# A graph layer with routed experts: the bias addition moved to another stage, the row factor to another engine

### Which function is being tuned?

```python
xn = _layernorm(x)
# graph attention: sums over the edges of a node, then a bias
attn = ex / jnp.maximum(denom[dst], 1e-10)
gnn  = segment_sum(h_src * attn[..., None], dst).reshape(n, 256) + bias
# mixing: h = xn + linear_attention(rmsnorm(xn, w_norm1)); rmsnorm's row factor r2 = rsqrt(mean(h*h) + eps)
mix  = h + w_norm2 * (h * r2)
x = x + gnn + mix
x = x + ffn(_layernorm(x))        # top 2 of 8 experts, chosen by a gate
```

### Which lines change?

The bias additions on GpSimd are gone, and with them the GpSimd program of the summing stage and the semaphore that ordered it. The bias is loaded in the node stage and added there by VectorE to the shared sums, one addition for each of the seven parts. The row factor is made by the scalar engine as one activation (copy with a scale for each partition and a bias of 1.0), put between its weight copy of a group and its copies of finished sums.

```diff
@@ sum_messages
-        @block.gpsimd
-        def _(pool):
-            pool.wait_ge(setup_in, 32)
-
-            def add_bias(t, s, i):
-                pool.wait_ge(hx_in[s], 32 * (i + 1))
-                nc.gpsimd.tensor_tensor(x2[:, s, :], x2[:, s, :], rows_sb[:, 0, :], ALU.add).then_inc(x2_ready, 1)
-
-            pipeline(pool, NN, [(0, add_bias)])
...
-            def scale_weights(t, s, i):
-                if again(t, 2):
-                    dve.wait_ge(scaled, t - 1)
-                V.tensor_scalar(factor[:, s, :], rows_sb[:, 1, :], r2[:, bass.ds(t, 1)], 1.0, ALU.mult, ALU.add
-                                ).then_inc(factor_ready, 1)
...
             def add_rows(t, s, i):
                 dve.wait_ge(scaled, t + 1)
-                dve.wait_ge(x2_ready, t + 1)
                 V.tensor_tensor(y[:, s, :], y[:, s, :], x2[:, s, :], ALU.add).then_inc(y_ready, 1)
-            dve.wait_ge(setup_in, 32)
-            pipeline(dve, NQ, [(1, mix_tile(scale_weights), NM), (0, onehots), (1, mix_tile(scale_rows), NM),
+            pipeline(dve, NQ, [(0, onehots), (1, mix_tile(scale_rows), NM),
                                (0, weigh), (1, mix_tile(add_rows), NM)], R)
...
+            def scale_weights(t, s, i):
+                if again(t, 2):
+                    act.wait_ge(scaled, t - 1)
+                nc.scalar.activation(factor[:, s, :], norm2[:], ACT.Copy, bias=1.0, scale=r2[:, bass.ds(t, 1)]
+                                     ).then_inc(factor_ready, 1)
...
-            pipeline(act, NQ, [(0, copy_weights), (1, place_last)], R)
+            act.wait_ge(setup_in, 16)
+            pipeline(act, NQ, [(0, copy_weights), (0, mix_tile(scale_weights), NM), (1, place_last)], R)
@@ finish_and_route
             load(0)
+            sp.dma_start(bias_rows[:], bias.rearrange("(o d) -> o d", o=1).broadcast_to([P, D])).then_inc(bias_in, 16)
...
                 done(V.tensor_tensor(shared[:].rearrange("p t (h d) -> p t h d", h=HEADS), sums[:, :, :, 0:HD],
                                      rec[:].unsqueeze(3).broadcast_to([P, PART, HEADS, HD]), ALU.mult))
+                dve.wait_ge(bias_in, 16)
+                done(V.tensor_tensor(shared[:], shared[:], bias_rows[:].unsqueeze(1).broadcast_to([P, PART, D]), ALU.add))
                 dve.wait_ge(y_in[n % 2], 16 * (n // 2 + 1))
```

More of the change, by code:

```diff
@@ L1255, with sum_messages @@
 NN = NT - 1
-def sum_messages(nc, c, mtab, dl, bank_plan, alpha, acc, x, bias, w_norm2, r2, ytab):
+def sum_messages(nc, c, mtab, dl, bank_plan, alpha, acc, x, w_norm2, r2, ytab):
     with ExitStack() as ctx:
@@ L1275, in sum_messages @@
         blank = sb("blank", [P, HX + P], BF16)
-        rows_sb = sb("rows_in", [P, 2, D])
+        norm2 = sb("norm2", [P, D])
         x2, h, y = sb("x2", [P, 2, D]), sb("h3", [P, 2, D]), sb("y", [P, 2, D])
@@ L1282, in sum_messages @@
         y_out = [sem(f"y_out{s}") for s in range(2)]
-        x2_ready, factor_ready, scaled, y_ready = (
-            sem("x2_ready"), sem("mix_factor_ready"), sem("mix_scaled"), sem("y_ready"))
+        factor_ready, scaled, y_ready = sem("mix_factor_ready"), sem("mix_scaled"), sem("y_ready")
         block = ctx.enter_context(nc.Block())
@@ L1291, in _ @@
             sp.dma_start(plan[:], bank_plan).then_inc(plan_in, 16)
-            for j, row in enumerate((bias, w_norm2)):
-                sp.dma_start(rows_sb[:, j, :], row.rearrange("(o d) -> o d", o=1).broadcast_to([P, D])
-                             ).then_inc(setup_in, 16)
+            sp.dma_start(norm2[:], w_norm2.rearrange("(o d) -> o d", o=1).broadcast_to([P, D])).then_inc(setup_in, 16)
             def load_rows(q, s, i):
@@ L1446, with finish_and_route @@
 assert PARTS * PART == NN
-def finish_and_route(nc, c, acc, ytab, out, gate_w, gate_b, w1t, w1, w1_in, w2t, w2, w2_in, xs, expert_row, row_of_tile):
+def finish_and_route(nc, c, acc, ytab, bias, out, gate_w, gate_b, w1t, w1, w1_in, w2t, w2, w2_in, xs, expert_row, row_of_tile):
     with ExitStack() as ctx:
@@ L1453, in finish_and_route @@
         sem = semaphores(nc, ctx)
-        gw, gb = sb("gw", [P, KC, EXPERTS]), sb("gb", [P, EXPERTS])
+        gw, gb, bias_rows = sb("gw", [P, KC, EXPERTS]), sb("gb", [P, EXPERTS]), sb("bias_rows", [P, D])
         late = EXPERTS - 2
@@ L1483, in finish_and_route @@
             "p (t e) -> p t e", e=EXPERTS)
+        bias_in = sem("bias7_in")
         consts_in, numbered, iota_ready = sem("gate_in"), sem("nodes_numbered"), sem("route_iota")
@@ L2000, in build @@
             softmax_numerators(nc, c, cut, cuts_within, alpha, big[:, 0:RL], big[:, RL:2 * RL], ss)
-            sum_messages(nc, c, mtab, dl, bank_plan, alpha, acc, io["x"], io["gnn_bias"], io["w_norm2"], ss, ytab)
+            sum_messages(nc, c, mtab, dl, bank_plan, alpha, acc, io["x"], io["w_norm2"], ss, ytab)
         with (nc.sbuf_tensor("w2", [P, EXPERTS, HIC, D], F32) as w2, nc.semaphore("w1_in") as w1_in,
@@ L2004, in build @@
               nc.sbuf_tensor("row_of_tile", [1, MT], I32) as row_of_tile):
-            finish_and_route(nc, c, acc, ytab, io["out"], io["gate_w"], io["gate_b"], io["w1t"], w1, w1_in,
+            finish_and_route(nc, c, acc, ytab, io["gnn_bias"], io["out"], io["gate_w"], io["gate_b"], io["w1t"], w1, w1_in,
                              io["w2t"], w2, w2_in, xs, expert_row, row_of_tile)
```

### What does the profiler show before the change?

The page is one execution under the profiler, slowest core; times in us unless marked ns, Lnnn a source line. Parts: engine busy times, 40 slices in busy tenths (PEclk is TensorE's granted clock), DMA queues, the critical chain, the costliest instruction groups (busy, mean ns, idle before and its releaser), DMA issues. The chain is left out here.

```text
span 3018.8 us, 48382 instructions
## 1 busy us (share of the span) xinstructions
PE 2343.4 (78%) x10497; PEld 1680.6 (56%) x10498; DVE 1965.8 (65%) x4281; ACT 894.5 (30%) x1962; POOL 1257.8 (42%) x1190
## 2 busy tenths in 40 slices
PE   2789476677677777651899999843399999999997
PEld 2456355555455555431666666543276767677775
DVE  6455688788698888758999898686134343434333
ACT  5345233333234333341333333310011111111111
POOL 4177577777777777720211111047212121211111
PEclk9999788889799889965999999955699999999999
DMA  6789688888998888840788888578222222222221
GB/s 169 247 263 316 214 280 275 270 267 286 279 293 273 280 276 268 246 81 33 263 278 273 274 277 277 183 243 289 63 33 35 32 34 33 34 34 34 34 32 25
DMA packets 259299, 558.05 MB, mean 185 GB/s; under 512 B 44094, under 2 KB 178283, under 8 KB 230810
## 3 DMA queue, kind: packets, MB, share of 16 engines
q1 hardware_dynamic: 178746, 287.09, 29.6%
q0 software_dynamic: 63600, 149.18, 20.5%
q10 hardware_dynamic: 16880, 121.02, 10.3%
HBM read 359.91 MB, written 197.20 MB: 185 GB/s over the span
## 5 line engine op out<-in xcount | busy, mean ns | idle before, releaser
L532 POOL DMA_INDIRECT msg<-htab,big x880 | 854.6, 971 | 354.4 <-issue 265.6
L975 PE MATMUL banks<-big,onehotT 128*128 x1760 | 539.8, 435 | 109.5 <-DVE eprod L1073 109.3
L1388 PE MATMUL banks<-msg,onehot 128*128 128x264 f32 x1760 | 463.9, 395 | 0.0
L1823 POOL DMA_INDIRECT out<-big,node x105 | 163.2, 1554 | 708.8 <-DVE big L1928 701.6
L975 PEld LDWEIGHTS banks<-big,onehotT 128*128 128x128 f32 x1760 | 341.5, 215 | 181.3 <-issue 131.8
L1073 DVE TENSOR_TENSOR eprod<-banks,enc 128x528 f32<-128x528 f32 x440 | 304.3, 705 | 176.8 <-PE banks L975 96.5
L1010 ACT ACTIVATE enc<-banks 128x528 f32<-128x528 f32 x440 | 267.9, 609 | 465.4 <-PE banks L969 322.3
L1876 PE MATMUL banks<-w,big 128*128 x1680 | 381.5, 380 | 2.4 <-DVE big L1919 2.4
L1854 PE MATMUL banks<-big 128*128 x840 | 380.6, 596 | 0.4 <-issue 0.2
L1876 PEld LDWEIGHTS banks<-w,big 128*128 128x128 f32 x1680 | 320.3, 191 | 90.9 <-issue 52.4
L1388 PEld LDWEIGHTS banks<-msg,onehot 128*128 128x128 f32 x1760 | 300.7, 190 | 69.2 <-issue 0.6
(11 more groups left out here) (322 smaller groups left out, 2632.6 us busy)
## 6 DMA issues: line engine op xcount, KB each, us to landing
mtab<-msg ACTq DMA_DIRECT2D x110, 1056.0 KB, 5.7
msg<-mtab SPq DMA_DIRECT2D x110, 1056.0 KB, 6.0
dl_all<-dlrows SPq DMA_DIRECT2D x110, 256.0 KB, 5.5
msg<-htab,big POOLq DMA_INDIRECT x880, 4.5
big<-xs SPq DMA_DIRECT2D x105, 132.5 KB, 2.1
big<-in_w1t SPq DMA_DIRECT2D x8, 1024.0 KB, 10.6
w<-in_w2t SPq DMA_DIRECT2D x8, 1024.0 KB, 12.4
att_cols<-attr_parts SPq DMA_DIRECT2D x330, 24.0 KB
```

The source lines that it names most:

```text
L532: nc.gpsimd.indirect_dma_start(msg[:, slot, k, :], None, htab, bass.IndirectOffsetOnAxis(ap=src[:, q * QUAD + k // 2, k % 2:k % 2 + 1], ax ...
L975: last = nc.tensor.matmul(hdst_ps[b][:, e, :], onehotT[:, s % 2, 2 * k + e, :], hrows[:, bass.ds(blk[k], 1), :].rearrange("p o n -> p (o n)"),
L1388: last = nc.tensor.matmul(bank(mine[k]), onehot[:, s, 2 * k + e, :], msg[:, s, 2 * k + e, :], start=False, stop=(e == 1), skip_group_check ...
```

### What were the times without the change?

| | |
|---|---|
| measured time | 3031.86 us, median of 3 runs (3028.79 to 3033.51) |
| the profiled execution | 3020.57 us, span 3018.8 us |
| TensorE busy | 2343.4 us, 78% |
| VectorE busy | 1965.8 us, 65% |
| ScalarE busy | 894.5 us, 30% |
| GpSimd busy | 1257.8 us, 42% |
| GpSimd's bias additions, 49 | 74.2 us, 1514 ns each |
| summing, 1480 to 1880 us: busy share | TensorE 93%, VectorE 90%, ScalarE 38%, GpSimd 14% |
| node stage, 1970 to 2090 us | TensorE at half clock (0.50) |

### What was predicted before the run?

TensorE was taken as the busy engine of the summing stage, its idle time mostly ending on the scalar engine. Terms of -3, +5 and +4 us summed to +6, giving 3037 us, range 3023 to 3052.

### What happened to the run time?

About level: a run takes 0.42% more time than it did.

The changed kernel took 3045.92 us (median of 5 runs, 3040.17 to 3046.26) against 3032.94 us for the kernel before in the same 5 rounds: ratio 1.0042, 95% interval [1.0027, 1.0056], slower by 13.0 us, or by 8 to 17 us by the interval.

What follows compares the result with a forecast made beforehand.

Steps and rivals of the forecast that it cites:

- the sum of +6: Whole kernel: -3 us for relief, +5 for factor operations, +4 for node-stage additions, giving 3037 us.
- the three terms: Summing stage: -3 us from relieving VectorE and GpSimd, +5 from scalar-engine factors; node stage: +4 from VectorE's bias additions.
- The node stage: Seven bias additions on VectorE, 14.2 us in full, partly absorbed or beside scatters, counted as 4 us.
- The first half: Node stage: three additions, 6.1 us, precede the first scatter; the 4.0 us wait for rows can absorb some.
- The second half: Node stage: the other four additions lie beside GpSimd's 98 scatters, which wait almost only for their own issue.
- VectorE's and GpSimd's relief: Summing stage: removing GpSimd's additions and VectorE's row factor buys little, counted as 3 us, at most 9.
- The bound of 9 us: Summing stage: 4.64 us a group with node-row work, 4.55 without; 0.09 us over 98 groups caps the gain.
- The factor on the scalar engine: Summing stage: 49 factor operations before the place copies TensorE awaits, 18.6 us in full, counted as 5 us.
- the nearest row: Summing stage: the scalar engine's copy of 128x264, 379 ns, taken as the duration of one factor operation.
- the plan reads: Summing stage: reading the plan from memory precedes the place copies; part of the factors' 18.6 us falls beside it.

### Why was the forecast right, and which of its terms were not?

**The main cause is the seven bias additions in the node stage.** They lengthened that stage from 207.0 to 215.2 us. With the bias moved alone it was 214.5 us and the kernel 0.26% slower; with the changed kernel's seven additions left out it was 207.6 us, and the kernel within 0.2% of the one before (ratio 1.0009, interval 1.0000 to 1.0019).

**Direction and range held** (3037 us forecast, 3023 to 3052; 3045.92 measured; the sum of +6 on 3031.86 is 3037.9). But the three terms were sized as -3, +5 and +4 us, and came out near -1, +6.9 and +8.2, which makes +14. A gain of 5.5 us that the forecast did not know of brings this back to about the 8.5 us by which the two stages grew. So the mechanism of the loss was named in part, and the nearness of the sum is in part luck.

**The node stage was put at +4 us; it is +8.2.** The forecast was that three of the seven additions stand ahead of the first scatter, 6.1 us, that the existing 4.0 us wait for rows absorbs some, and that the other four lie hidden beside the scatters. The first half holds in outline: the first scatter came 52.0 us after the last copy of sums instead of 46.8, 5.2 later. The wait for rows did shrink by 2.9 us, but a wait for the newly loaded bias took 1.6. The second half fell: the scatters took 139.5 us from first to last instead of 136.7. With the additions only in the last four parts they took 139.1, with those of the first three only, 136.8. The step that failed was to take GpSimd's scatters as independent of VectorE because they wait almost only for their own issue: a scatter beside an addition of two tensors took 1.75 us instead of 0.96. The trace of the kernel before had the sign, which the forecast did not read: a longest scatter of 1.99 us against a median of 0.96, and long ones beside VectorE's additions there too. Slower issues make busy time, not idle time, so the waits did not show it: idle before the scatters stayed at 38.8 us, while their busy time rose by 5.2. GpSimd's small power operations between them gave 2.4 us back (13.1 to 10.7).

The Trainium skill says of this, in "SBUF — State Buffer", section "SBUF: two separate sides", that a VectorE operation with two inputs from that memory and a GpSimd operation that reads it take a shared pair of ports by an exclusive lock, the loser blocked until the other ends. The trace agrees as far as it goes: scatters of 1.75 us end 0.84 us after the VectorE addition beside them, those beside the one-input operations keep 0.96 us, and VectorE's additions keep their 2.02 to 2.03 us, so that only the scatters lose. No run here looked at the ports themselves.

**VectorE's and GpSimd's relief was put at 3 us, at most 9; GpSimd's part is about 1.** With the bias moved alone the weighing fell from 1350 to 1220 ns, yet 400 us held 345 clearings as before; summing took 512.4 us instead of 513.2, and VectorE waited 60.2 us for messages instead of 37.8. With the factor moved as well, GpSimd's silence is worth as little: 513.5 us instead of 514.6. The bound of 9 us came from comparing the stage with and without node rows. It bounded the gain correctly and was far above it: VectorE was waiting for messages already. What VectorE gains when the row factor leaves it was not measured alone; it is contained in the next figure.

**The factor on the scalar engine was put at 5 us of its 18.6; it is 6.9.** That is the difference of two kernels that end the scalar engine's loop alike and differ in where the factor is made: summing took 514.6 us with it on the scalar engine and 507.7 with it on VectorE. The timeline agrees: in the loop each factor delays the first copy of sums by 0.14 us (2.25 us after the weight copy begins, 2.11 without), and 49 x 0.14 is 6.9 us. One factor took 509 ns and not the 379 of the nearest row, so 24.9 us in full instead of 18.6. That most of it runs under the plan reads, two of 909 ns in every group, was seen rightly. In the stage's total only 1.4 us of the price appear (514.6 instead of 513.2), because of what follows.

**Missed altogether: the change made the last groups quicker.** The pipeline helper ends an engine's loop at the shortest of its stages, in steps of four. The factor has 98 steps and the sums 110, so the scalar engine's loop now ends after 96 groups instead of 108, and twelve groups more are written out with constant addresses. That alone, made in the kernel before, took summing from 513.2 to 507.7 us and the kernel to a ratio of 0.9983 (0.9973 to 0.9994). The last fourteen groups took 58.7 us instead of 62.6 from their first clearing to their last, and their copies of sums start 1.81 us after the weight copy instead of 2.11. So the 6.9 us that the factor costs are mostly hidden by 5.5 us that have nothing to do with the factor; with the factor moved alone the kernel did not move (1.0006, 0.9995 to 1.0017).

**What stays open.** The marks of the two profiles account for 7.5 us: 0.3 in the summing, 8.2 in the node stage, -1.0 in the experts. The timed loss is 13.0 us, at least 8 by its interval. The two halves timed alone, 0.26% and 0.06%, come to 9.7 us. The rest may be spread: the stages ahead, in which no kernel differs, ended anywhere from 1438.7 to 1450.8 us in eight profiles. The four kernels with the factor moved and GpSimd's program gone had the four latest, 1446.2 to 1450.8. Whether that is chance was not tried.

### What carries over to other kernels?

Work taken off engines that are ahead of the bottleneck turns into waiting; look at which operation TensorE's own waits end on, and price the change there, in the queue of that engine too. Work put into a stage that another engine seems to bound is not free until it is known that the two don't slow each other: compare the duration of the supposed bound's operations beside the kind of operation that is to be added (a longest far above the median, here 1.99 us against 0.96, is the sign to look for). And when a stage is added to a software pipeline, look at which part of the program leaves the loop; time the same loop bounds without the new work before the work is given the credit.

### What did the runs show of the hardware that was not expected?

- Reading four plan values into registers takes 909 ns on the scalar engine's queue, twice in a group, and 333 ns on TensorE's (medians of 220 and 110). An activation of 509 ns put in front of the reads delayed what follows them by 0.14 us only.
- The same steps written out with constant addresses instead of a loop saved 0.30 us from the weight copy to the first copy of sums (2.11 to 1.81), and TensorE's waits for the scalar engine, 3.0 us in 50 before, no longer appear. Which part of the loop cost the 0.30 us was not tried.
- The issue of an indirect scatter stretched from 0.96 to about 1.75 us beside a VectorE addition of two tensors, and not beside statistics of one.
